# Six of sixteen closing sums placed among the later pages of a routed expert stage, and routing laid out in other slots

**Profile.** One profiled execution on the slowest core, in us unless ns is written; L12 is line 12 of the kernel. 1 busy time (PEld: TensorE's weight loads), 2 busy tenths in 40 slices (PEclk: granted clock), 3 DMA queues, 4 the chain that ended last, 5 costly groups with the idle time before them and its releaser, 6 DMA issues.

```text
span 705.8 us, 11285 instructions
## 1 busy us (share of the span) xinstructions
PE 542.6 (77%) x2878; PEld 431.2 (61%) x2878; DVE 345.4 (49%) x1567; ACT 338.7 (48%) x870; POOL 303.0 (43%) x337
## 2 busy tenths in 40 slices
PE   6899987979699574827865866568989888798883
PEld 4667765767477463715753754447878776576541
DVE  6346884757547273515442373224444433343674
ACT  4556763636355261305432542326666665465465
POOL 3100044453626335162356436444555555565243
PEclk9989995869667595558876897669999999999997
DMA  2741212211211101235333433525555555540693
GB/s 81 195 154 39 60 58 62 64 58 56 80 50 57 50 29 56 76 119 165 103 90 99 134 103 119 150 76 148 163 161 160 152 164 163 168 125 23 227 350 140
DMA packets 58228, 79.81 MB, mean 113 GB/s; under 512 B 11182, under 2 KB 37803, under 8 KB 58166
## 3 DMA queue, kind: packets, MB, share of 16 engines
q1 hardware_dynamic: 48940, 61.64, 30.0%
q0 software_dynamic: 8640, 16.93, 7.0%
q10 hardware_dynamic: 586, 0.53, 0.2%
HBM read 47.85 MB, written 25.84 MB: 104 GB/s over the span
## 4 chain that ended last, share of the span: by engine, by line
PE 43%; another core or an unknown queue 20%; DVE 12%; issue 8%; ACT 8%; DMA 3%; SPq 1%; DVEq 1%; ACTq 1%; POOL 1%; POOLq 0%
PE pu L1233 10%; PE py L1178 4%; PE p L1161 4%; PE ph L1171 3%; PE py L1179 3%; PE p L1166 3%; DVE z L973 3%; DMA weights<-ys 2%; ACT t3a L612 2%; ACT hT L633 2%; PE pm L1292 2%; DVE z L978 2%; DVE yp L999 2%; PE pu L1268 1%
## 5 line engine op out<-in xcount | busy, mean ns | idle before, releaser
L554 POOL DMA_INDIRECT ys<-yp,xp x142 | 139.8, 984 | 153.1 <-DVE yp L999 118.4
L547 POOL DMA_INDIRECT xs<-x,place_i x128 | 124.6, 974 | 105.0 <-DVE x L903 70.3
L1233 PEld LDWEIGHTS pu<-hT,aT 128*128 128x128 f32 x512 | 98.4, 229 | 99.2 <-ACT hT L633 60.1
L1233 PE MATMUL pu<-hT,aT 128*128 128x32 f32 x512 | 112.5, 308 | 50.3 <-ACT hT L633 28.7
L633 ACT ACTIVATE hT<-pu,bu 16x32 f32<-16x32 f32 x256 | 78.6, 307 | 149.5 <-PE pu L1233 91.2
L624 ACT ACTIVATE hid<-z 128x512 f32<-128x512 f32 x103 | 64.7, 628 | 63.4 <-DVE z L978 47.0
L1178 PE MATMUL py<-wp,hid 128*128 128x128 f32 x284 | 62.9, 306 | 32.6 <-DVE yb L994 13.1
L973 DVE SCALAR_TENSOR_TENSOR z<-p,wp,t3a 128x256 f32<-128x256 f32 x71 | 34.3, 483 | 96.4 <-ACT t3a L612 52.0
L1178 PEld LDWEIGHTS py<-wp,hid 128*128 128x128 f32 x284 | 50.8, 211 | 47.2 <-DVE yp L999 16.3
L535 POOL TENSOR_TENSOR rstd_in<-ve_in,neghalf 128x4 f32<-128x4 f32 x16 | 16.4, 1025 | 108.9 <-DVE ve_in L769 108.7
L674 ACT ACTIVATE xpT<-pt 128x256 f32<-128x256 f32 x71 | 27.2, 383 | 68.0 <-remote 57.6
(11 more groups left out here) (247 smaller groups left out, 1042.0 us busy)
## 6 DMA issues: line engine op xcount, KB each, us to landing
wp<-packed SPq DMA_DIRECT2D x71, 320.0 KB
xp<-xs SPq DMA_DIRECT2D x71, 130.0 KB
weights<-ys SPq DMA_DIRECT2D x16, 512.0 KB, 5.2
xt<-in_L_attn_x SPq DMA_DIRECT2D x16, 256.0 KB, 3.1
x<-x SPq DMA_DIRECT2D x16, 256.0 KB, 2.6
packed<-weights SPq DMA_DIRECT2D x1, 2560.0 KB, 8.5
ys<-yp,xp POOLq DMA_INDIRECT x142
yb<-x SPq DMA_DIRECT2D x16, 128.0 KB, 2.4
```

Source lines behind the costliest of these rows:

```text
L547: g.indirect_dma_start(out=xs[:, :], out_offset=bass.IndirectOffsetOnAxis(ap=place_i[b % NB][:, c, t * Q + q:t * Q + q + 1], axis=0), in_= ...
L554: g.indirect_dma_start(out=ys[:, :], out_offset=bass.IndirectOffsetOnAxis(ap=xp[j % NX][:, h, DEST:DEST + 1].bitcast(int32), axis=0), in_= ...
L1233: nc.tensor.matmul(pu[k % 2][:, step_cols(t)], aT[:, :], before, start=False, stop=True, skip_group_check=True).then_inc(h_ps, 1)
```

**Starting point.**

| what | us |
|---|---|
| time, median of 3 runs | 708.19 (705.37 to 712.74) |
| the profiled execution's own time | 707.84 |
| its span in the profile | 705.8 |
| TensorE busy | 542.6 (77%) |
| VectorE busy | 345.4 (49%) |
| ScalarE busy | 338.7 (48%) |
| GpSimd busy | 303.0 (43%) |

**Reference program.**

```python
# layer 1: a recurrent scan over S = 256 steps with a gate
xn = layernorm(x, ln_w, ln_b)
u = xn @ Ws.T + bs + xn @ Wi.T + bi
h = tanh(h @ A.T + u_t)                       # 256 steps in order, 16 states
x = layernorm(x + (H @ Wo.T + bo) * sigmoid(xn @ Wg.T + bg) + x)
# layer 2: mixture of 8 experts, the best 2 of each token, and one shared expert
scores = softmax(x @ gate_w.T); idx = top_k(scores + gate_b, 2)
expert(x) = silu((x @ w1 + b1) * (x @ w3 + b3)) @ w2 + b2
y = sum of scores[e] * expert_e(x) over the two; z = shared expert(x)
out = layernorm(x + y + z + x)
```

**Modification.** The second phase's pages are ordered in two turns: first what is left of tiles 0 to 9 for each expert, then the rest. So when page 46 (EARLY_PAGES = 47) is scattered, tiles 0 to 9 are complete in ys. The sums of tiles 0 to 5 (SOON) start from there, four slots apart, and add on VectorE alone; the other ten stay behind the last page as before. Six shared units instead of four are kept behind the last page. Routing of a group takes about 20 slots instead of 31, the table is cut into parts at slots of their own in the first phase (in the second all parts but one, which is empty there, share a slot), and the loads of padding wait for the page ends alone. The reciprocal root has 8 operations instead of 10.

```diff
-    ROUTE = dict(top=46, tanh=49, exp=51, score=54, best=56, take=60, choose=64, rank=73, place=75, weigh=77, count=77, table=78, scatter=77)
+    ROUTE = dict(top=46, tanh=48, exp=49, score=51, best=53, take=55, choose=57, rank=61, place=63, weigh=66, count=65, table=67, sums=72, passed=75, pages=78, rest=80, scatter=66)
...
+        9: dict(top=46, tanh=47, exp=48, score=50, best=52, take=54, choose=56, rank=61, place=63, weigh=65, count=65, table=67, sums=72, passed=75, pages=78, rest=80, scatter=65),
...
-    APART, FILL, AFTER, BETWEEN = 0, 0, 4, 3
+    APART, FILL, AFTER, BETWEEN = 0, 0, 6, 3
...
-    SUM_AT = {k: SLOT[UNIT_OF_PAGE[sum(PAGES) - 1]]["send"] + 4 + 3 * k for k in range(TILES)}
...
+    SOON, GAP = 6, 4
+    STORED = [SLOT[UNIT_OF_PAGE[j - 1]]["send"] for j in (EARLY_PAGES, sum(PAGES))]
+    SUM_AT = {k: STORED[0] + 4 + GAP * k if k < SOON else STORED[1] + 4 + 3 * (k - SOON) for k in range(TILES)}
+    SUM_SOON = dict(load=-2, add=0, add_too=1, stats=2, stats_too=3, rstd=5, scale=6, norm0=7, norm1=8, store=10)
+    SUM_LAST = dict(load=-5, add=0, fold=1, add_too=2, stats=3, stats_too=3, rstd=4, scale=6, norm0=7, norm1=8, store=9)
...
-                sp.wait_ge(table_ready, 2)
+                sp.wait_ge(ends_ready, 1)
...
-                    if k == 0:
+                    if k in (0, SOON):
                         for i in range(NY):
-                            last = max(j for j in range(sum(PAGES)) if j % NY == i)
+                            last = max(j for j in range(sum(PAGES) if k else EARLY_PAGES) if j % NY == i)
                             sp.wait_ge(y_scattered[i], page_done(last))
...
+                    tt(out=ysum[i % 2][:, :, :] if k >= SOON else yo[i % 4][:, :, :], in0=yl[i % NL][:, part, 0, :],
+                       in1=yl[i % NL][:, part, 1, :], op=ALU.add).then_inc(ysum_ready, 1)
...
+                    pass_pages(1, TABLE + 11)
+                    jump_pages(1, TABLE + 12)
```

More of the change, by code:

```diff
@@ new lines, in rnn_gate_moe_block @@
+        11: dict(top=46, tanh=48, exp=50, score=52, best=54, take=56, choose=59, rank=65, place=67, weigh=70, count=70, table=71, sums=71, passed=71, pages=71, rest=73, scatter=71),
+        13: dict(top=44, tanh=45, exp=46, score=46, best=47, take=47, choose=48, rank=49, place=50, weigh=50, count=50, table=50, sums=50, passed=50, pages=50, rest=52, scatter=52),
+        15: dict(top=28, tanh=28, exp=29, score=29, best=30, take=30, choose=31, rank=32, place=32, weigh=33, count=33, table=33, sums=33, passed=33, pages=33, rest=35, scatter=34)}
@@ L65, in rnn_gate_moe_block @@
+    RATE = {9: 1, 11: 2, 13: 2, 15: 2}
     PAD_AT, PAGES_FROM = 276, 250
@@ L215, in scatters @@
             first = routed("scatter", b)
-            rate = 2 if tiles[-1] in ROUTE_LATE else 1 if closes(b) else 0.5
+            rate = RATE.get(tiles[-1], 0.5)
             if n >= first:
@@ L250, in rnn_gate_moe_block @@
         wp = [sb(f"wp{i}", [P, WIDE]) for i in range(NW)]
-        passed, jump = ([wp[i][0:1, 0:PAGES[0] * E].rearrange("p (j e) -> p j e", e=E), sb(f"late{i}", [1, PAGES[1], E])] for i in range(2))
         xpT = [sb(f"xpT{i}", [D, PAGE]) for i in range(NP)]
@@ L314, in rnn_gate_moe_block @@
             "p (q c d) -> p q c d", q=Q, c=2) for i in range(NL)]
+        passed, jump = ([wp[i][0:1, 0:PAGES[0] * E].rearrange("p (j e) -> p j e", e=E),
+                         weights[0:1, 2 * i:2 * i + 2, :].rearrange("p a f -> p (a f)")[:, 0:PAGES[1] * 2 * E].rearrange("p (j e) -> p j e", e=2 * E)]
+                        for i in range(2))
         FOLD = 3
@@ L380, in summed_rows, with of_sum @@
         def summed_rows(i, q):
-            return po[i % 4][:, q * D:(q + 1) * D] if q < FOLD else yo[i % 4][:, q, :]
+            return po[i % 4][:, q * D:(q + 1) * D] if q < FOLD and i >= SOON else yo[i % 4][:, q, :]
+        def of_sum(k):
+            return slice(FOLD if k >= SOON else 0, Q)
         def kept_of(k):
@@ L479, in _ @@
                     load_page(j, c)
-                k = summed(n, -8)
+                k = summed(n, "load")
                 if k is not None:
-                    if k == 0:
+                    if k in (0, SOON):
                         for i in range(NY):
-                            last = max(j for j in range(sum(PAGES)) if j % NY == i)
+                            last = max(j for j in range(sum(PAGES) if k else EARLY_PAGES) if j % NY == i)
                             sp.wait_ge(y_scattered[i], page_done(last))
                     wait(sp, ysum_ready, k - NL + 1)
-                    wait(sp, po_ps, k - NL + 1)
+                    wait(sp, po_ps, k - NL + 1 - SOON)
                     sp.dma_start(yl[k % NL][:, :, :, :].rearrange("p q c d -> p (q c d)"),
                                  ys[2 * TOK * k:2 * TOK * (k + 1), :].rearrange("(p r) d -> p (r d)", p=P)).then_inc(yl_loaded[k % NL], 16)
-                k = summed(n, 9)
+                k = summed(n, "store")
                 if k is not None:
@@ L781, in mid_root, with then @@
                 y, ve_ = rstd["mid"][k % 2][:, :], ve["mid"][k % 2][:, :]
+                def then(step):
+                    v.wait_ge(root_step, ROOT * k + step)
                 if part == 0:
@@ L786, in mid_root @@
                                             op0=ALU.mult, op1=ALU.add).then_inc(root_step, 1)
-                else:
[L788 to L791, removed]
+                elif part == 1:
+                    then(1)
+                    nc.vector.scalar_tensor_tensor(out=root_a[:, :], in0=y, scalar=-0.5, in1=y, op0=ALU.mult, op1=ALU.mult).then_inc(root_step, 1)
+                    then(2)
+                    tt(out=root_b[:, :], in0=root_a[:, :], in1=ve_, op=ALU.mult).then_inc(root_step, 1)
+                    then(3)
+                    nc.vector.scalar_tensor_tensor(out=y, in0=root_b[:, :], scalar=1.5, in1=y, op0=ALU.add, op1=ALU.mult).then_inc(root_step, 1)
+                else:
+                    then(4)
+                    nc.vector.scalar_tensor_tensor(out=root_a[:, :], in0=y, scalar=THIRD, in1=y, op0=ALU.mult, op1=ALU.mult).then_inc(root_step, 1)
+                    then(5)
                     tt(out=root_b[:, :], in0=root_a[:, :], in1=ve_, op=ALU.mult).then_inc(root_step, 1)
-                    v.wait_ge(root_step, done + 2)
-                    nc.vector.scalar_tensor_tensor(out=y, in0=root_b[:, :], scalar=1.5, in1=y, op0=ALU.add, op1=ALU.mult).then_inc(root_step, 1)
+                    then(6)
+                    nc.vector.scalar_tensor_tensor(out=root_a[:, :], in0=root_b[:, :], scalar=-1.25 / THIRD, in1=root_b[:, :],
+                                                   op0=ALU.add, op1=ALU.mult).then_inc(root_step, 1)
+                    then(7)
+                    nc.vector.scalar_tensor_tensor(out=y, in0=root_a[:, :], scalar=1.875, in1=y, op0=ALU.add, op1=ALU.mult).then_inc(root_step, 1)
             def columns(b):
@@ L891, in route_weigh, with twice @@
                 j = columns(b)
-                for c in range(2):
-                    ins = tt(out=hot[:, c, 0:j, :], in0=srow[:, 0:j, :], in1=across(place[:, c, 0:j]), op=ALU.is_equal)
-                ins.then_inc(route_step, 1)
+                def twice(t):
+                    return t.unsqueeze(1).to_broadcast([P, 2, j, E])
+                tt(out=hot[:, :, 0:j, :], in0=twice(srow[:, 0:j, :]), in1=place[:, :, 0:j].unsqueeze(3).to_broadcast([P, 2, j, E]),
+                   op=ALU.is_equal).then_inc(route_step, 1)
@@ L895, in route_weigh @@
                 chained(b, 21)
-                for c in range(2):
-                    ins = tt(out=won[:, c, 0:j, :], in0=hot[:, c, 0:j, :], in1=ex8["wt"][:, 0:j, :], op=ALU.mult)
-                ins.then_inc(route_step, 1)
+                tt(out=won[:, :, 0:j, :], in0=hot[:, :, 0:j, :], in1=twice(ex8["wt"][:, 0:j, :]), op=ALU.mult).then_inc(route_step, 1)
                 chained(b, 22)
[L900 to L903, removed]
+                for t, k in enumerate(GROUPS[b]):
+                    r = (k % NE) * 2 * Q
+                    ins = nc.vector.tensor_reduce(out=x1[:, r:r + 2 * Q, GAIN].rearrange("p (c q) -> p c q", c=2),
+                                                  in_=won[:, :, t * Q:(t + 1) * Q, :], op=ALU.add, axis=AX.X)
@@ L904, in route_weigh, with tabled, pages_of @@
                 ins.then_inc(gain_ready, 1)
[L906 to L911, removed]
+            def tabled(step):
+                v.wait_ge(table_step, step)
+            def pages_of(src, dst, shift, step):
+                tabled(step)
+                nc.vector.tensor_scalar(out=over[:, :], in0=src, scalar1=1.0 / PAGE, scalar2=shift * (PAGE - 1) / (2 * PAGE),
+                                        op0=ALU.mult, op1=ALU.add).then_inc(table_step, 1)
+                tabled(step + 1)
+                nc.vector.tensor_scalar(out=whole[:, :], in0=over[:, :], scalar1=ROUNDER, scalar2=None, op0=ALU.add).then_inc(table_step, 1)
+                tabled(step + 2)
```

(136 more changed lines are left out.)

60 lines of the change are left out of this document (33 added, 27 removed).

**After the run.** The edit cost 1.1% of the run time.

| | before | after |
|---|---|---|
| median, us (42 runs each) | 708.61 | 715.76 |
| lowest to highest, us | 698.97 to 715.25 | 707.66 to 722.59 |
| the profiled execution's own time, us | 707.84 | 722.17 |
| its span, us | 705.8 | 720.4 |

The ratio of the times is 1.0108 (95% interval 1.0087 to 1.0129): slower by 1.1%, some 7 to 8 us, and outside the range that was forecast. The medians are of all runs, while the ratios leave out each kernel's runs over 1.5% above its fastest; the profiled execution of after is one of those, so its trace shows more of the loss than the median has.

The account below looks back on a forecast made before the run. It took the scan to set the pages' start, TensorE as busiest during pages, and a last stretch of sums alone. Terms -13 - 3 - 2 + 7 + 2 = -9 us gave 699 us, between 688 and 711.

Parts of the forecast that it names:

- routing in 20 slots: Routing in the scan: counted as nothing, like the cheaper root, since pages start at the same slot and the scan sets it.
- 13 us off the end for six sums at 2.17 us: Last stretch, only tile sums: taking six of 16 tiles out, at 2.17 us each, saves 13 us.
- 3 us for two more units behind the last page: Behind the last page: two more shared units fill ScalarE's 8.0 us of idle, put at 3 us gained.
- 2 us for the earlier page ends: Second table: page ends cast at 423.3 us, queues waited until 426.8; handing over sooner gains about 2 us.
- 7 + 2 us given back beside the pages: Six sums compete with pages: a quarter of about 28 us lands, 7 us; one sync-queue wait for scatters costs 2 us.
- All terms but the scan's, -9 us: Whole kernel: -13 - 3 - 2 + 7 + 2 = -9 us, with routing and the cheaper root counted as nothing.
- The strongest way to the other side: Sync queue waits at each early sum's load and store, delaying page loads 4 us each: 721 us; no chance of its own.

**Why the prediction was wrong.**

**The step that failed: the forecast counted routing in 20 slots as nothing, since the pages start at the same slot and the scan sets it.** The slot stayed, but the slots in front of it grew longer. In the traces the last scan step moved from 333.2 to 348.0 us, and this is the main cause of the slower time. With the scatters' and gains' slots alone put back from 66 to 77 the last step was at 333.7 us and the kernel as fast as before (ratio 0.9983, 0.9941 to 1.0026, against 1.0108 with the change). By these ratios the scan makes 1.25%, some 9 us, of a miss of 17 us (699 forecast, 715.76 measured). The other 8 are the rest of the sum: the forecast had it at -9 us, and it came to about nothing.

**How.** A pair of tiles has 16 scatters, which GpSimd issues in trains, that is back to back, 1.3 us from start to start, as far as its other work lets it. While a long train runs, the scan's steps stop for some us: TensorE's signals come late (one matmul's 2.8 us behind the end that the profile models for it), and the tanh that waits for it starts late. TensorE has little to do, its granted clock falls to 1.2 GHz and comes back only 10 to 17 us later. Before, the trains of a pair ran nearly into one, 13 scatters long, and a rest of 3 did little harm (no step gap over 1.8 us, though behind one of the three the clock fell): a tile of 22 to 25 us, then one of 15 to 18. With the earlier slots the same scatters fell into a train of 8 and, 10 to 14 us later, one of 6: a stop and a fall of the clock in each tile, 21 to 23 us for all. Of the 14.8 us in the trace this cost 11.7 in tiles 6 to 9. Another 6.0 are tile 5 (19.5 us instead of 13.4), on which the first train fell now and not on tile 6; 4.2 came back in tiles 10 to 12, since before a train of 11 fell on tile 12 (25.1 us). That it is the train and not the scatter was shown by a wait ahead of each scatter for the scan's step of its slot: tiles of 15 to 17 us, last step at 289.9 us, 665.05 us in all (ratio 0.9386). Why a train holds up TensorE, which waits for none of its data, is open.

**Point by point, the other terms:**

- 13 us off the end for six sums at 2.17 us: 9.3 us in the trace. The late ten take 2.59 us each, since their loads now come five slots ahead instead of eight and stand behind stores on the sync queue; eight slots gave 2.08 us a tile, though no shorter kernel was seen. Two of the six early tiles were normalized only behind the last unit's SiLU (at 681.6 and 684.3 us, the SiLU at 681.0).
- 3 us for two more units behind the last page, by filling ScalarE's idle time there: not seen. In the traces pages 33 to 46 took 49.4 us with the two units moved behind and 50.9 with them put back, 1.5 us of gain; from page 70 to the last SiLU it took 23.7 and 17.2 us, 6.5 of cost (the latter kernel ran on another chip). The times do not tell the two kernels apart (1.0108 with six, 1.0089 with four).
- 2 us for the earlier page ends: the padding did start 0.9 us behind the cast and not behind the table, but page 0 to page 33 took 192.4 us against 192.9.
- 7 + 2 us given back beside the pages: 4.5 us in the trace between pages 47 and 70, and 1.2 of the 7.7 us by which the stage behind the last page grew, if the two units' 6.5 are taken off. That is some 6 us, an estimate from these traces: the size is about right.
- All terms but the scan's, -9 us: from page 0 to the end the trace has 387.3 us before and 387.0 with the change, 387.9 with scatters and gains alone put back, and 379.5 with the whole routing put back to its old slots. That last kernel took 705.02 us (708.78 before, ratio 0.9885), 4 us less by the medians and 8 by the ratio. So one trace of three bears the sum out and two show nothing of it; why that one does is open, as the programs from page 33 on are the same.
- That the early sums pay was right: with all sums at the end and four units there, and the new routing, the kernel took 725.90 us, ratio 1.0264, 1.5% or 11 us more than with the change; 7 of them lie in the pace of the sixteen late tiles there, 39.6 us instead of 32.6.
- The strongest way to the other side, page loads held up on the sync queue by 4 us for each early sum, did not happen: it would have cost 24 us, and pages 47 to 70 grew by 4.5 in all.

**What to carry to other kernels.**

A slot list fixes the order, not the time: an engine that has no wait of its own runs its work in a burst, so when work is moved to earlier slots, look at what it then falls together with, in a stage that seems untouched too. Where a serial chain depends on TensorE's clock, count the falls of the clock and not the busy shares: in tiles 6 to 9 here two short stops a pair of tiles (44 us a pair) cost more than one long one (37 to 39 us). A wait that paces a burst of scatters by the chain that it disturbs was worth 51 us here, more than any re-ordering that was tried.

**What the runs showed of the hardware.**

- Trains of indirect scatters (128 rows each, 0.96 us on GpSimd, some 1.3 us from start to start) come with gaps of 2 to 5 us between steps of a chain that waits for none of their data. Between 58 and 257 us of the two traces, trains of 6 and more had them each time (twelve trains), trains of 5 three times of four, trains of 3 never.
- In these stretches TensorE's signals come late, 0.4 to 4.7 us behind the ends that the profile models for its matmuls; ScalarE's never do, VectorE's did 13 times in the kernel before (0.5 to 2.0 us) and once after. The cause is open.
- After such a stop the granted clock stayed at 1.2 GHz for 10 to 17 us in the changed kernel's scan, while TensorE was busy again; a tile that takes 13.4 us at 2.4 GHz took 21 to 23 us with a stop and such a spell.
